# Two row tiles worked on together in the expert stage, with neighbouring matmuls writing to two PSUM banks in turn

## What was changed

The function that did one expert unit is replaced by one that does two, for tiles i and i + 1. For each k it issues the three products for both tiles, the two tiles by turns, so that no two neighbouring matmuls write to the same PSUM bank. Each tile still gets its 24 matmuls in the same order, with its own weights loaded for each of them. The wait for free banks is now one for each pair, for the later tile of the two; both tiles' `unit_done` signals come from the last two matmuls of the pair. The first step of each chunk and the tower steps are as before, and so are ACT, DVE, POOL and SP.

```diff
--- before.py
+++ after.py
@@ -355,10 +355,21 @@
                 rows = slice(i * P, (i + 1) * P)
                 return product(i, k, x_high[:, k, rows], x_low[:, k, rows], b)
 
-            def expert_unit(i, b):
+            def expert_pair(i, b):
+
                 for k in range(KT):
-                    _, last = expert_product(i, k, b)
-                last.then_inc(unit_done, 1)
+                    right_high, right_low = slab_high[b][:, k, :], slab_low[b][:, k, :]
+                    for n in (i, i + 1):
+                        nc.tensor.matmul(z[n][:, :], x_high[:, k, n * P:(n + 1) * P], right_high,
+                                         start=(k == 0), stop=False)
+                    for n in (i, i + 1):
+                        nc.tensor.matmul(z[n][:, :], x_high[:, k, n * P:(n + 1) * P], right_low,
+                                         start=False, stop=False)
+                    for n in (i, i + 1):
+                        last = nc.tensor.matmul(z[n][:, :], x_low[:, k, n * P:(n + 1) * P], right_high,
+                                                start=False, stop=(k == KT - 1))
+                        if k == KT - 1:
+                            last.then_inc(unit_done, 1)
 
             def tower_unit(i, b):
                 for k in range(KT):
@@ -419,14 +430,14 @@
                     for half in range(HALVES):
                         j = e * HALVES + half + 1
                         slab_split(c, j)
-                        for i in range(TILES):
-                            bank_free(c, j, i)
-                            expert_unit(i, (half + 1) % 2)
+                        for i in range(0, TILES, 2):
+                            bank_free(c, j, i + 1)
+                            expert_pair(i, (half + 1) % 2)
                 j = EXPERT_STEPS - 1
                 slab_split(c, j)
-                for i in range(TILES):
-                    bank_free(c, j, i)
-                    expert_unit(i, j % 2)
+                for i in range(0, TILES, 2):
+                    bank_free(c, j, i + 1)
+                    expert_pair(i, j % 2)
                 for t in range(TASKS):
                     slab_split(c, EXPERT_STEPS + t)
                     for i in range(TILES):
```

## What the kernel has to compute

```python
B, D, H, E, T, HT = (512, 1024, 1024, 8, 4, 512)       # x here has 2048 rows
expert_out = jax.nn.relu(jnp.einsum('bd,ehd->bhe', x, We))
gate = jax.nn.softmax(jnp.einsum('bd,ted->bet', x, Wg), axis=1)
gated = jnp.einsum('bhe,bet->bht', expert_out, gate)
h1 = jax.nn.relu(jnp.einsum('bht,tkh->bkt', gated, Wt1))
out = jnp.einsum('bkt,tk->bt', h1, Wt2)
```

## Baseline

| what | value |
|---|---|
| median of 3 runs | 1802.1 us (1798.61, 1802.10, 1805.42) |
| the profiled execution, span from first to last instruction | 1798.7 us |
| PE busy | 1771.4 us (98%), 7776 matmuls |
| PEld busy | 1457.7 us (81%) |
| DVE busy | 936.7 us (52%) |
| ACT busy | 542.1 us (30%) |
| POOL busy | 810.5 us (45%) |
| mean granted TensorE clock | 0.999 |
| PE idle for lack of gt_low | 12.1 us in 14 waits, the longest 2.5 us |
| PE idle at the start of the kernel | 11.6 us |

### One profiled run, no edit

One profiled execution on the slowest core, in us unless ns is written; L12 is line 12 of the kernel. 1 busy time (PEld: TensorE's weight loads), 2 busy tenths in 40 slices (PEclk: granted clock), 3 DMA queues, 4 the chain that ended last, 5 costly groups with the idle time before them and its releaser, 6 DMA issues.

```text
span 1798.7 us, 21771 instructions
## 1 busy us (share of the span) xinstructions
PE 1771.4 (98%) x7776; PEld 1457.7 (81%) x7776; DVE 936.7 (52%) x1331; ACT 542.1 (30%) x662; POOL 810.5 (45%) x339
## 2 busy tenths in 40 slices
PE   7999999999999999999999999999999999999999
PEld 6888888877888888887788888888778888888877
DVE  4555445575345544567444455446744455445663
ACT  4222222234222222223422222222332222223232
POOL 5444444446544444444644444444474444444442
PEclk9999999999999999999999999999999999999999
DMA  5222332298332332239832222224973222222493
GB/s 213 94 93 98 104 101 96 97 305 274 107 102 96 104 103 94 93 116 298 257 107 105 95 93 93 93 93 144 303 229 116 94 93 93 93 93 93 149 299 113
DMA packets 71148, 244.66 MB, mean 136 GB/s; under 512 B 8032, under 2 KB 40928, under 8 KB 49888
## 3 DMA queue, kind: packets, MB, share of 16 engines
q1 hardware_dynamic: 71136, 244.51, 41.7%
HBM read 210.89 MB, written 33.59 MB: 136 GB/s over the span
## 4 chain that ended last, share of the span: by engine, by line
PE 43%; issue 34%; POOL 15%; DMA 5%; SPq 2%; DVE 1%; ACT 0%; POOLq 0%; ACTq 0%; DVEq 0%
PE z L349 14%; POOL slab_low L222 14%; PE z L351 14%; PE z L350 14%; DMA blocks<-gated 3%; SPq L160 1%; DMA raw<-x 1%; DMA raw<-wt 1%; POOL x_low L222 0%; DVE gt_low L490 0%; DVE gated L474 0%; ACT gt_high L283 0%; POOLq L243 0%; DMA gt_raw<-blocks 0%; PE parts_ps L382 0%
## 5 line engine op out<-in xcount | busy, mean ns | idle before, releaser
L222 POOL TENSOR_TENSOR slab_low<-raw,slab_high 128x1024 fp32r<-128x1024 f32 x320 | 775.1, 2457 | 929.6 <-ACT slab_high L258 929.5
L474 DVE SCALAR_TENSOR_TENSOR gated<-z,gate,gated 128x512 f32<-128x512 f32 x896 | 610.9, 745 | 582.7 <-ACT z L276 582.7
L349 PE MATMUL z<-slab_high,x_high 128*128 128x512 f32 x2048 | 798.2, 390 | 11.6 <-DVE wg_split L514 11.6
L350 PE MATMUL z<-slab_low,x_high 128*128 128x512 f32 x2048 | 797.6, 389 | 0.0
L351 PE MATMUL z<-slab_high,x_low 128*128 128x512 f32 x2048 | 797.4, 389 | 0.0
L349 PEld LDWEIGHTS z<-slab_high,x_high 128*128 128x128 f32 x2048 | 384.9, 188 | 91.8 <-issue 11.6
L350 PEld LDWEIGHTS z<-slab_low,x_high 128*128 128x128 f32 x2048 | 385.0, 188 | 80.0
L351 PEld LDWEIGHTS z<-slab_high,x_low 128*128 128x128 f32 x2048 | 384.9, 188 | 79.9
L276 ACT ACTIVATE z<-z 128x512 f32<-128x512 f32 x256 | 149.0, 582 | 958.8 <-PE z L351 958.8
L258 ACT ACTIVATE slab_high<-raw 128x1024 fp32r<-128x1024 f32 x320 | 313.3, 1049 | 48.9 <-PE z L349 23.5
L349 PE MATMUL z<-slab_high,gt_high 128*128 128x512 f32 x512 | 202.3, 395 | 12.3 <-DVE gt_low L490 12.1
(11 more groups left out here) (30 smaller groups left out, 92.5 us busy)
## 6 DMA issues: line engine op xcount, KB each, us to landing
raw<-we SPq DMA_DIRECT2D x127, 1024.0 KB, 5.1
raw<-wt SPq DMA_DIRECT2D x32, 1024.0 KB, 7.3
blocks<-gated SPq DMA_DIRECT2D x64, 512.0 KB, 4.5
gt_raw<-blocks SPq DMA_DIRECT2D x256, 128.0 KB, 4.7
raw<-x SPq DMA_DIRECT2D x6, 1024.0 KB, 10.0
gated<-x SPq DMA_DIRECT2D x4, 512.0 KB, 8.1
raw<-we SPq DMA_DIRECT2D x2, 512.0 KB, 6.5
wt_all<-wt SPq DMA_DIRECT2D x1, 1024.0 KB, 12.5
```

The source lines that it names most:

```text
L222: return eng.tensor_tensor(low[:, q * KP:(q + 1) * KP, :], value, high[:, q * KP:(q + 1) * KP, :].bitcast(F32), ALU.subtract)
L349: first = nc.tensor.matmul(z[i][:, :], left_high, right_high, start=(k == 0), stop=False)
L350: nc.tensor.matmul(z[i][:, :], left_high, right_low, start=False, stop=False)
L474: last = nc.vector.scalar_tensor_tensor(out=acc, in0=z[i][:, :], scalar=g, in1=acc, op0=ALU.mult, op1=ALU.add)
```

## Expected

PE, busy 98% of the span, was taken to bound the kernel. Losses of 2.1 + 5.2 + 1 = 8.3 us in each of 4 chunks, 33 us, gave 1835 us, range 1818 to 1850.

## Timing with the edit

Run time went up by 2.0%.

The changed kernel takes 1836.4 us (median of 4 runs, 1832.9 to 1841.9) against 1800.4 us for the kernel before (4 runs, 1797.8 to 1805.4). The ratio is 1.0195 with a 95% interval of 1.0167 to 1.0224: slower by about 36 us. The profiled execution of the changed kernel is the fastest of its four (1832.9 us), so some 4 of the 36 us do not show in it; the other three have a mean granted clock of 0.988 to 0.990 where it has 0.991.

The account below looks back on a forecast made before the run.

Parts of the forecast that it names:

- No gain from the banks: Paired matmuls: alternating PSUM banks changes nothing, as starts are already 0.22 to 0.23 us apart with or without a bank change.
- The strongest rival: 5,760 paired matmuls: alternation closes the cadence to 0.213 us, giving back about 80 us, about 1756 us; faster given 0.07.
- The wait at the entry: First pair of each chunk: PE waits for tile 1's bank instead of tile 0's, about 2.1 us lost.
- The wait at the exit: Last expert step into first tower: DVE handles the later tile 2 before gt_low of tile 0, about 5.2 us lost.
- Nothing waits inside the paired steps: Inside the stage: a pair lasts 10.9 us, relus and adds of two tiles need about 6.6, so no wait.
- The term for later towers: Towers after the first of each chunk: they may wait another 1 us per chunk.
- a few us of clock: After the longer idle: the clock may fall and add a few us, not included in the 33 us sum.

## Afterwards

### Why the prediction was right, and the step that missed

The prediction was 1835 us (1818 to 1850), made of 2.1 us at the entry and 5.2 us at the exit of the paired steps plus 1 us for later towers, in each of four chunks, on 1802 us. Measured were 1836.4 us, 36 us more than before, with a ratio of 1.0195 (1.0167 to 1.0224).

**Main cause.** The change makes PE hand tiles over, and take their banks back, two at a time, and PE pays for it at the two ends of the paired steps. Into the first pair it waits for the bank of tile 1 instead of tile 0; into the first tower it waits for DVE, which gets tile 2 one unit (5.4 us) later and puts its adds ahead of gt_low of tile 0 (the low part of the tower's input, the last thing made before a tower unit can begin). From the start times of the matmuls these are 2.15 and 5.21 us more in each chunk, 29.4 us of the 32.3 us between the two profiled spans. With the last expert step alone done tile by tile the kernel took 1819.5 us, and with the first one too 1810.4 us, while 13 of 15 steps still alternated. With the pairs kept and all alternation taken out it took 1832.9 us, a ratio of 1.0196, the same loss as with the change.

**No gain from the banks: right.** The prediction argued from a few places where PE changes bank in the kernel before, at a distance of 0.23 us like the others beside them. (Counted from the step's start, the change of tile that it read is from tile 1 to tile 2, not from 0 to 1, which alters nothing.) From the first to the last of the 1440 matmuls of a chunk's 15 expert steps, chunk 1 took 326.17 us before and 326.33 us with alternation, and 326.17 us in every chunk of the kernel with the first and the last of these steps tile by tile. The strongest rival, a cadence of 0.213 us and 1756 us in the end, did not come about at any place. The granted clock stayed at 1.00 through 326.50 us of alternation in chunk 1. The page "TensorE: Matmul & The Clock Gate" of the Trainium skill, section "A second HAM failure mode: psum-queue depth-cycling", tells of a kernel in which cycling through PSUM banks went with short idle times and a clock that moved between its two levels. Here alternation brought neither.

**The wait at the entry: right.** The pair waits until the bank of its second tile is read. Predicted were 2.1 us, from DVE's 0.66 us for each multiple; measured were 2.15 us between the matmuls, 1.99 us of it in the list of waits, four times.

**The wait at the exit: right, and for the reason given, by a small margin.** Predicted were 5.2 us, set by DVE's order (adds and transpose of tile 2, then gt_low of tile 0) and not by the way through DRAM. Measured were 5.22 us, four times; in chunk 0 gt_high was ready at 374.3 and DVE began gt_low at 375.02, right behind tile 2's transpose, which had begun at 374.39. In the four chunks gt_high was ready 0.7 to 1.1 us before gt_low was begun. So putting gt_low ahead of tile 2 on DVE would win back about 1 us of the 5.2 at most (an estimate from these rows; not tried), as tile 0's own sums come late as well.

**Nothing waits inside the paired steps: right.** PE's list of waits has the one for a bank four times, once at each entry, and none in the steps behind it.

**The term for later towers was wrong, and so was leaving the clock out of the sum.** The prediction gave later towers 1 us more of waits in each chunk, and spoke of a few us of clock without adding them. In fact the low clock cost 11.0 us more than before (64 matmuls at 0.427 instead of 0.227 us, against 9), and the later waits and gaps between towers shrank by 8.8 us. (The listed waits for gt_low behind the first one of each chunk fell from 12.1 to 7.1 us, where 4 us more were forecast.) The added cost and the saving nearly cancel, so a term of 4 us stood for +11.0 and -8.8 (and 0.7 us at the matmuls behind the entries), and in this part it is luck that the total came out so close. Extra matmuls in the wait showed the link: the towers then began at full clock, their later waits for gt_low came back (16.5 us in 18 waits, 1.0 us of it at the first towers, against 7.1 us), and the kernel took 1835.5 us, as with the change. So in the towers PE's clock did not set the pace, and what it cost there was mostly time that PE would have waited for gt_low.

**What stays open.** With the first and the last of the paired steps undone the kernel is still 9 us slower than before (ratio 1.0059, 1.0039 to 1.0079); its profile shows 4.3 us, of which 2.6 are longer gaps into the first tower and 2.0 are in the towers, and none lies in the alternating steps. DVE transposes tile 0's sums 1.05 us later there, behind the pair of the step ahead of the last one; a kernel without that pair was not tried. About 4 of the 36 us of the change are not in its profiled execution, and what the slower ones spend them on is not known.

### What to carry to other kernels

Before grouping two units of work on the engine that bounds the kernel, look at the first and the last group: inside a steady stage a later signal is hidden by the next unit's work, at the ends it is not. Price it by the engine that must act between: how long its queue is ahead of the one piece that the bounding engine waits for. Price the other path to that piece too; here the two ended within 0.7 to 1.1 us of each other, so a cure for one alone would have given little. And an effect of banks can be read in places where the old trace already changes bank: the start times of the kernel before gave the answer here.

### What the runs showed of the hardware

At the full clock the matmuls of 128x128 on 128x512 (fp32r) start 0.2267 us apart, whether the bank changes or not, whether they accumulate or not, and also when 22 in a row name the same weights and the same moving data. At the low clock they start 0.427 us apart, less than twice as much. The Trainium skill, "TensorE: Matmul & The Clock Gate", section "Wait — 56ns, not 53.3ns?", has 426.7 ns for 512 columns at the low clock, with which the trace agrees, and 215.7 ns at the full one; here it is 226.7 ns, and the measurement decides. What takes the 11 ns was not looked for.

The low clock came after the idle times of 5.2 to 5.5 us at the exits every time (four of four in the changed kernel and four of four with pairs and no alternation). After the waits of 1.99 us at the entries it came at one of four places in the changed kernel, but at three of four in each of the other three kernels that have them: pairs without alternation, the last expert step tile by tile, and the extra matmuls. Between towers a wait of 2.39 us was followed by it in the changed kernel, one of 2.5 us in the kernel before was not. The same wait can leave the clock alone or not, so a price for it in a forecast is a range: 0 or about 1.6 us behind the short one, 2.0 to 2.6 us behind the long one (10 to 13 matmuls of 0.2 us more in the changed kernel).
